# Part of the pairwise slots laid out with the batch on the partitions and summed by ScalarE, TensorE sums of six tiles

## What was changed

In each chunk the 12 fold tiles (24 slots) that join nodes 0 to 7 with six of the moving pairs become 24 "batch" tiles of one slot. There the piece of 128 batch rows is the stationary matrix and the weights are moving, so the batch lies on the partitions and eight edges of 64 numbers lie along each half of the row. VectorE multiplies by the batch-first input into `bprod`; ScalarE sums each edge by an activation over 128 x 64 with an accumulator output, 16 in a tile, 1,536 in all. These tiles have no GpSimd add and no TensorE sum. The slots are 780 as before. Sums are made for six tiles at a time (62 groups; 105 before). Spilled own tiles are 36 (20 before). Buffers for inputs shrink to make room.

```
-MOVING = 14
-MULT = 13
+MOVING = 13
+MULT = 10
+BPROD = 3
+WB = 2
+XN = 6
-TILES = 4
+TILES = 6
-OUTS = 4
+OUTS = 3
+REDUCE = 3
+BEHIND = 5
+BATCH_PAIRS = list(range(8, N // 2, 2))
+NB = CH // P
...
+    fold = [("fold", 2 * q + a, m) for q in range(1, NQ) for m in range(q) for a in range(2)
+            if m > 1 or 2 * q + a not in BATCH_PAIRS]
+    batch = [("batch", a, b) for a in BATCH_PAIRS for b in range(NB)]
     own = [("own", d, k) for d in range(NQ // 2) for k in range(3)]
     out = []
-    for i, tile in enumerate(folds):
+    for i, tile in enumerate(fold):
         out.append(tile)
-        if i % 6 == 5 and len(own) > 2:
+        if batch and 4 * i >= 48 + 11 * (24 - len(batch)):
+            out.append(batch.pop(0))
+        if len(own) > 2 and 5 * i >= 20 + 24 * (15 - len(own)):
             out.append(own.pop(0))
...
+SPILLED = [j for j, (_, (kind, d, k)) in enumerate(ALL) if kind == "own" and (k == 0 or k == 1 and d < 4)]
...
-        if FIRST_SLOT[j + 1] >= FIRST_SLOT[(g + 1) * TILES] + LAG:
+        if g < NGROUPS and v >= LAST_SLOT[SUMMED[g * TILES + TILES - 1]] + LAG:
             out.append(("sums", g))
...
+            def batch_slot(v, ch, pair, b):
...
                 for u in range(2):
                     rows = slice(64 * u, 64 * u + 64)
+                    mm = pe.matmul(ps_slot(v)[:, u, :], moving_of(ch, pair)[rows, P * b:P * b + P], wB[rows, n % WB, :],
+                                   start=True, stop=True)
                 mm.then_inc(t_ready, 1)
...
             def sums(g):
+                tiles = SUMMED[g * TILES:(g + 1) * TILES]
...
+                for i, j in enumerate(tiles):
...
+                    s = i // 2
                     for u in range(2):
+                        q = 2 * (i % 2) + u
+                        mm = pe.matmul(ps_sums(g)[32 * q:32 * q + 32, :], pick[:, 32 - 4 * s:64 - 4 * s], low_of(j)[:, u, :],
                                        start=s == 0, stop=s == TILES // 2 - 1)
...
+                elif kind == "batch":
+                    n, i = ch * NB + b, BATCHES[j]
+                    dve.wait_ge(x_nat_ready[n % XN], 16 * (n // XN + 1))
+                    if i >= BPROD:
+                        dve.wait_ge(reduced, 16 * (i - BPROD + 1))
+                    product(v, bprod[:, i % BPROD, :, :], twice(x_nat[:, n % XN, :]))
...
+            def reduce_edge(i, e):
...
+                if e == 0:
+                    act.wait_ge(prod_ready, BY_DVE[LAST_SLOT[j] + 1])
...
+                products = bprod[:, i % BPROD, e // 8, e % 8 * E:e % 8 * E + E]
+                act.activation(products, products, ACT.Copy, accum_out=b_out[:, n % 2, b, e:e + 1]).then_inc(reduced, 1)
...
+            for what, k in ORDER + [("end", FIRST_SLOT[-1] + BEHIND)] * (16 * BPROD):
                 if what == "sums":
+                    out_sums(k)
+                elif k in SPILLED_SLOTS:
+                    spill_slot(SPILLED_SLOTS.index(k))
+                if what != "sums":
+                    for _ in range(REDUCE):
+                        if edge < 16 * len(BATCH_TILES) and LAST_SLOT[BATCH_TILES[edge // 16]] + BEHIND <= k:
+                            reduce_edge(edge // 16, edge % 16)
+                            edge += 1
```

More of the change, by code:

```diff
@@ L30 @@
 WSLOTS = 6
-MOVING = 14
-MULT = 13
+MOVING = 13
+MULT = 10
 LOW = 14
 HIGH = 4
-TILES = 4
+BPROD = 3
+WB = 2
+XN = 6
+TILES = 6
 LAG = 10
 OWN = 4
+WARM = 4
+OUTS = 3
 SPILL = 2
-WARM = 4
-OUTS = 4
+REDUCE = 3
+BEHIND = 5
+BATCH_PAIRS = list(range(8, N // 2, 2))
+NB = CH // P
 def chunk_tiles():
-    folds = [("fold", 2 * q + a, m) for q in range(1, NQ) for m in range(q) for a in range(2)]
+    fold = [("fold", 2 * q + a, m) for q in range(1, NQ) for m in range(q) for a in range(2)
+            if m > 1 or 2 * q + a not in BATCH_PAIRS]
+    batch = [("batch", a, b) for a in BATCH_PAIRS for b in range(NB)]
     own = [("own", d, k) for d in range(NQ // 2) for k in range(3)]
     out = []
-    for i, tile in enumerate(folds):
+    for i, tile in enumerate(fold):
         out.append(tile)
-        if i % 6 == 5 and len(own) > 2:
+        if batch and 4 * i >= 48 + 11 * (24 - len(batch)):
+            out.append(batch.pop(0))
+        if len(own) > 2 and 5 * i >= 20 + 24 * (15 - len(own)):
             out.append(own.pop(0))
+    assert not batch
     return out + own
@@ L58 @@
 ALL = [(ch, t) for ch in range(CHUNKS) for t in CHUNK]
-NSLOT = [2 if t[0] == "fold" else 1 for _, t in ALL]
+KIND = [t[0] for _, t in ALL]
+NSLOT = [2 if kind == "fold" else 1 for kind in KIND]
 FIRST_SLOT = [sum(NSLOT[:j]) for j in range(len(ALL) + 1)]
-FOLDS = [sum(n == 2 for n in NSLOT[:j]) for j in range(len(ALL) + 1)]
+LAST_SLOT = [FIRST_SLOT[j + 1] - 1 for j in range(len(ALL))]
 VS = FIRST_SLOT[NT]
[L63 to L66, removed]
+FOLDS = [KIND[:j].count("fold") for j in range(len(ALL) + 1)]
+BATCHES = [KIND[:j].count("batch") for j in range(len(ALL) + 1)]
+BATCH_TILES = [j for j in range(len(ALL)) if KIND[j] == "batch"]
+SPILLED = [j for j, (_, (kind, d, k)) in enumerate(ALL) if kind == "own" and (k == 0 or k == 1 and d < 4)]
+SPILLED_SLOTS = [FIRST_SLOT[j] for j in SPILLED]
+SPILLS = [sum(i < j for i in SPILLED) for j in range(len(ALL) + 1)]
+BY_DVE = [v - sum(s < v for s in SPILLED_SLOTS) for v in range(FIRST_SLOT[-1] + 1)]
+W_NO = [FIRST_SLOT[j] % VS - (BATCHES[j] - BATCHES[j // NT * NT]) for j in range(len(ALL))]
+NGH = -(-(VS - len(BATCH_PAIRS) * NB) // GROUP)
+SUMMED = [j for j in range(len(ALL)) if KIND[j] != "batch"]
+PLACE = {j: i for i, j in enumerate(SUMMED)}
+NGROUPS = len(SUMMED) // TILES
+assert len(SUMMED) % TILES == 0
 OWN_EDGES = [[(0, (1, 3)), (1, (2, 3))],
@@ L76, in pairs_of @@
     kind, a, b = tile
-    return (a, a) if kind == "fold" else [(4 * a, 4 * a), (4 * a + 3, 4 * a + 3), (4 * a + 1, 4 * a + 2)][b]
+    return [(4 * a, 4 * a), (4 * a + 3, 4 * a + 3), (4 * a + 1, 4 * a + 2)][b] if kind == "own" else (a, a)
 PAIRS = list(dict.fromkeys(pair for tile in CHUNK for pair in pairs_of(tile)))
@@ L87, in pe_order @@
     out, g = [], 0
-    for j in range(len(ALL)):
-        out += [("slot", v) for v in range(FIRST_SLOT[j], FIRST_SLOT[j + 1])]
-        if FIRST_SLOT[j + 1] >= FIRST_SLOT[(g + 1) * TILES] + LAG:
+    for v in range(FIRST_SLOT[-1]):
+        out.append(("slot", v))
+        if g < NGROUPS and v >= LAST_SLOT[SUMMED[g * TILES + TILES - 1]] + LAG:
             out.append(("sums", g))
@@ L97 @@
 SLOT_AT = [p for p, (what, _) in enumerate(ORDER) if what == "slot"]
-SPILLED = [FIRST_SLOT[j] for j, (_, (kind, _, k)) in enumerate(ALL) if kind == "own" and k == 0]
-BY_DVE = [v - sum(s < v for s in SPILLED) for v in range(FIRST_SLOT[-1] + 1)]
 SUMS_AT = [p for p, (what, _) in enumerate(ORDER) if what == "sums"]
@@ L111, in edges_of @@
     kind, a, b = tile
+    if kind == "batch":
+        return [(r, 2 * a + u) for r in range(8)]
     if kind == "fold":
@@ L131, in build @@
         mult = sb("mult", [P, MULT, 2, CH])
+        x_nat = sb("x_nat", [P, XN, CH])
+        wB = sb("wB", [P, WB, CH])
         xo = sb("xo", [P, OWN, 2, CH])
@@ L135, in build @@
         high = sb("high", [P, HIGH, 2, CH])
+        bprod = sb("bprod", [P, BPROD, 2, CH])
+        b_out = sb("b_out", [P, 2, NB, 16])
         spill = sb("spill", [P, SPILL, 2, CH])
@@ L150, in build @@
         mult_ready = [sem(f"mult_ready{i}") for i in range(MULT)]
+        x_nat_ready = [sem(f"x_nat_ready{i}") for i in range(XN)]
+        wb_ready = [sem(f"wb_ready{i}") for i in range(WB)]
         own_ready = [sem(f"own_ready{i}") for i in range(OWN)]
@@ L157, in build @@
         fold_ready = sem("fold_ready")
+        reduced = sem("reduced")
         sums_done = sem("sums_done")
         sums_out = sem("sums_out")
+        b_stored = [sem(f"b_stored{i}") for i in range(2)]
         stored = [sem(f"stored{i}") for i in range(OUTS)]
@@ L178, in ps_sums, with wb_no, low_of, sums_before_low @@
             return ps[:, SUMS_AT[g] % RING, 0, :]
-        def by_spill(first, end):
-            return sum(FIRST_SLOT[first] <= v < FIRST_SLOT[end] for v in SPILLED)
+        def wb_no(ch, pair):
+            return ch * len(BATCH_PAIRS) + BATCH_PAIRS.index(pair)
+        def low_of(j):
+            return low[:, PLACE[j] % LOW, :, :]
+        def sums_before_low(j):
+            return (PLACE[j] - LOW) // TILES + 1 if PLACE[j] >= LOW else 0
         block = ctx.enter_context(nc.Block())
@@ L191, in wait_position_free, with wait_w, slot @@
                         pe.wait_ge(sums_out, i + 1)
-                    elif i in SPILLED:
-                        pe.wait_ge(spill_ready, SPILLED.index(i) + 1)
+                    elif i in SPILLED_SLOTS:
+                        pe.wait_ge(spill_ready, SPILLED_SLOTS.index(i) + 1)
                     else:
                         pe.wait_ge(prod_ready, BY_DVE[i + 1])
-            def wait_w(v):
-                if v == 0:
+            def wait_w(ch, n):
+                if ch == 0 and n == 0:
```

(180 more changed lines are left out.)

33 lines of the change are left out of this document (19 added, 14 removed).

## What the kernel has to compute

```
B, N, E = (2048, 40, 64)         # r_inputs: (2048, 40, 64) f32, param: (64, 780, 64) f32
# rowidx, colidx: all 780 pairs i < j of the 40 nodes
p = inputs[:, rowidx]
q = inputs[:, colidx]
out = jnp.einsum('bie,fie,bif->bi', p, param, q)
return out[:, None, :]
```

## The kernel as it stood

| | |
|---|---|
| time, median of 3 | 905.64 us |
| the profiled execution's own time | 906.01 us |
| its span | 904.1 us |
| granted TensorE clock, mean | 1.000 |
| PE busy, share, instructions | 898.0 us, 99%, x4808 |
| DVE | 865.9 us, 96%, x769 |
| ACT | 84.5 us, 9%, x126 |
| POOL | 883.7 us, 98%, x384 |
| chain that ended last, by engine | PE 96%; POOL 3% |
| PE idle, all waits named | 2.7 us |

### Its profile

The page is one execution under the profiler, slowest core; times in us unless marked ns, Lnnn a source line. Parts: engine busy times, 40 slices in busy tenths (PEclk is TensorE's granted clock), DMA queues, the critical chain, the costliest instruction groups (busy, mean ns, idle before and its releaser), DMA issues.

```text
span 904.1 us, 12606 instructions
## 1 busy us (share of the span) xinstructions
PE 898.0 (99%) x4808; PEld 337.3 (37%) x4808; DVE 865.9 (96%) x769; ACT 84.5 (9%) x126; POOL 883.7 (98%) x384
## 2 busy tenths in 40 slices
PE   9999999999999999999999999999999999999997
PEld 4333333333333333333333333333333333333332
DVE  7999999999999999999999999999999999999996
ACT  1000101000101000101000101010101000101001
POOL 6999999999999999999999999999999999999997
PEclk9999999999999999999999999999999999999999
DMA  9544435366643543436655444353665544535321
GB/s 354 199 170 152 158 132 177 115 221 210 217 167 128 186 151 131 164 114 226 220 194 175 135 169 153 129 170 106 244 223 173 176 139 163 187 105 187 105 97 46
DMA packets 63275, 150.77 MB, mean 167 GB/s; under 512 B 7024, under 2 KB 7280, under 8 KB 63216
## 3 DMA queue, kind: packets, MB, share of 16 engines
q1 hardware_dynamic: 47808, 121.92, 40.0%
q10 hardware_dynamic: 15408, 28.06, 8.4%
HBM read 122.42 MB, written 27.53 MB: 166 GB/s over the span
## 4 chain that ended last, share of the span: by engine, by line
PE 96%; POOL 3%; POOLq 0%; ACT 0%; issue 0%; ACTq 0%; DVE 0%
PE ps L211 74%; PE ps L231 21%; POOL low L318 3%; PE ps L241 0%; POOLq L123 0%; POOL low L314 0%; ACT o_blk L335 0%; ACT spill L329 0%; ACTq L337 0%; DVE zeros L262 0%; POOLq L313 0%; ACTq L328 0%
## 5 line engine op out<-in xcount | busy, mean ns | idle before, releaser
L318 POOL TENSOR_TENSOR low<-low,high 128x1024 f32<-128x1024 f32 x360 | 838.2, 2381 | 15.0 <-DVE high L280 14.5
L211 PE MATMUL ps<-moving,wT 64*128 64x512 f32 x3120 | 704.3, 598 | 0.4
L280 DVE TENSOR_TENSOR low<-ps,mult 128x1024 f32<-128x1024 f32 x360 | 437.1, 1214 | 27.7 <-PE ps L211 27.1
L211 PEld LDWEIGHTS ps<-moving,wT 64*128 64x128 f32 x3120 | 290.6, 186 | 414.9 <-issue 286.6
L280 DVE TENSOR_TENSOR high<-ps,mult 128x1024 f32<-128x1024 f32 x360 | 436.3, 1212 | 0.0
L231 PE MATMUL ps<-low,pick 128*32 128x512 f32 x1680 | 203.0, 598 | 1.6 <-POOL low L318 1.6
L335 ACT ACTIVATE o_blk<-ps 128x512 f32<-128x512 f32 x105 | 62.7, 597 | 759.1 <-PE ps L231 759.1
L231 PEld LDWEIGHTS ps<-low,pick 128*32 128x32 f32 x1680 | 44.2, 109 | 146.3 <-DVE low L280 67.0
L280 DVE TENSOR_TENSOR low<-ps,xo 128x1024 f32<-128x1024 f32 x40 | 48.2, 1214 | 2.1 <-PE ps L211 2.1
L314 POOL TENSOR_TENSOR low<-spill,xo 128x1024 f32<-128x1024 f32 x20 | 47.5, 2376 | 0.0
L329 ACT ACTIVATE spill<-ps 128x1024 f32<-128x1024 f32 x20 | 20.5, 1024 | 56.4 <-PE ps L211 56.4
(11 more groups left out here) (1 smaller groups left out, 0.1 us busy)
## 6 DMA issues: line engine op xcount, KB each, us to landing
wT<-w SPq DMA_DIRECT2D x155, 320.0 KB, 2.9
xo<-xd SPq DMA_DIRECT2D x60, 512.0 KB, 4.0
out<-o_blk ACTq DMA_DIRECT2D x105, 256.0 KB, 2.0
moving<-xv SPq DMA_DIRECT2D x79, 256.0 KB, 4.4
mult<-xm SPq DMA_DIRECT2D x35, 512.0 KB, 4.5
moving<-xv ACTq DMA_DIRECT2D x1, 256.0 KB, 3.4
mult<-xm SPq DMA_DIRECT2D x1, 256.0 KB, 4.0
mult<-xm ACTq DMA_DIRECT2D x1, 256.0 KB, 4.3
```

The costliest lines, as they stand in the source:

```text
L211: mm = pe.matmul(ps_slot(v)[:, u, :], wT[rows, v // GROUP % WSLOTS, v % GROUP * P:v % GROUP * P + P], moving_of(ch, pairs[u])[rows, :], st ...
L280: dve.tensor_tensor(to, ps_slot(v), by, ALU.mult).then_inc(prod_ready, 1)
L318: pool.tensor_tensor(low[:, j % LOW, :, :], low[:, j % LOW, :, :], high[:, FOLDS[j] % HIGH, :, :], ALU.add).then_inc(fold_ready, 1)
```

## Measured

The edit cost 2.1% of the run time.

The changed kernel takes 924.93 us (median of 4 runs, 924.17 to 925.25) against 905.78 us on the same chip (905.62 to 906.45): a ratio of 1.0209, 95% interval 1.0191 to 1.0226. It is 19 us slower, where 882 us was forecast.

A forecast was written before the change was run, and what follows sets the result against it. TensorE and VectorE were taken to bound the kernel in turn. VectorE's 844 us of products, 25 us in the groups and 13 us at start and end gave 882 us, range 865 to 902.

The forecast's parts named there:

- the two ends: Start and end of the kernel, outside VectorE's run of products: 13 us in the forecast's sum.
- TensorE and VectorE in turn: Bound of the kernel before: VectorE at 9.05 us per eight slots and group; TensorE, some 8.1 us, where an own tile shortens it.
- the two engines' totals: Whole changed kernel: TensorE alone needs about 865 us, VectorE 744 products at 1.135 us, 844 us.
- longer sums drain the ring: Behind six-tile groups: 3.4 us of products must cover 2.7 us sums plus 0.9 us slot; VectorE idles up to 28 us.
- The sum took 25 us for all groups: VectorE's idle time in the 62 groups of sums, entered as 25 us in the forecast total.
- VectorE's products: VectorE's work in the changed kernel: 744 products at 1.135 us, 844 us.
- The cost side: Loss from six-tile sums: VectorE idles up to 0.45 us in most of 62 groups, up to 28 us.
- VectorE's gain: VectorE has 744 products instead of 760, 16 x 1.13 = 18 us less.
- GpSimd's relief: GpSimd loses 48 adds and gains 16 products, about 74 us less of 884 us, no longer near the limit.
- TensorE's saving of 27 us: Sums on TensorE go from 105 groups (194 us) to 62 (167 us), some 27 us less.
- A row sum: One of ScalarE's 1,536 64-wide sums: guessed 0.3 us with accumulator output, 460 us with the rest, well below the span.
- The named danger: ScalarE sums at 0.5 us delay copies that free positions and product buffers: about 965 us; slower overall had chance 0.13.

## Review

### Why the prediction was wrong

The prediction was 882 us (865 to 902) and faster; the kernel takes 924.9 us against 905.8 us. The main cause is the step from four to six tiles for a group of sums. A group of six holds TensorE for 2.72 us and one of four for 1.85 us. Meanwhile VectorE has only the three products in the ring of four PSUM positions to work on. With groups of four in the otherwise unchanged new kernel the time was 891.4 us, 33.6 us less, and VectorE's waits for TensorE fell from 64.7 to 30.7 us. With groups of six as the only edit to the old kernel it was 936.9 us (one run), 31 us more. From the old kernel to the changed one, VectorE's idle time behind the groups grew by 36 us (24.4 to 60.2), its products shrank by 18 us and the two ends grew by 1 us, which is the 19 us lost.

- What bounds the kernel. The prediction said TensorE and VectorE in turn, TensorE where an own tile makes a group shorter. The traces bear that out, but in the kernel before TensorE's turns are short: 23 us of idle time of VectorE lie behind the 55 groups that come six or seven slots after the group ahead, and about 2 us behind all others. The rest is VectorE's pace: start, products at 1.14 us each, idle behind groups, and end add up to the span in both kernels (904.2 and 923.1 us). That the two engines' totals lie close (TensorE 865 us, VectorE 844 us in the forecast) says little about this, because each group of sums is a matter of who comes late, not of totals.
- The step that failed: "longer sums drain the ring ... so VectorE idles up to 0.45 us in most of the 62 groups, up to 28 us". The mechanism is the one that set the time, but its size was wrong. The prediction's own terms, 2.7 us of sums and 0.9 us for the next slot against 3.4 us of products, leave 0.2 us; the 0.45 us was not worked out from them. The time from the start of a slot to its product was put at 0.9 us, the pace of slots; the trace has 1.27 us. The three products cover 3 x 1.13 - 0.13 = 3.26 us, as the group starts only 0.13 us after the first of them began. That makes a group 2.72 + 1.27 - 3.26 = 0.73 us late. Two kinds of groups that cost more had no term: those that start late because TensorE has not caught up (12 of the 62, 1.19 us of idle time each), and those near a spilled slot, which ScalarE copies out and which holds nothing for VectorE (21 of the 62, 1.31 us each). The sum took 25 us for all groups; 60.2 us were measured. Of the 41 us between the forecast and the profiled span of 923.0 us, 35 us are this term. Another 4 us are VectorE's products (848.0 us against 844), and 2 us the two ends (14.9 against 13).
- The cost side was never set against the kernel before. Its groups were on the near side of the limit: 1.85 + 1.27 = 3.12 us against the 3.26 us that three products cover. Without a spill near, those that started in time idled 0.00 us, and 0.14 us is the mean with the late ones. The extra round of 0.87 us crosses the limit, and the mean becomes 0.80 us. Having 43 fewer groups could not make up for that.
- VectorE's gain was right. 16 products less, 18 us forecast; its busy time fell by 17.2 us. With the 20 spills of before in place of 36, the kernel took 933.5 us, so the added spills return 8.6 us of it; the other 9.2 us go into longer waits for TensorE (64.7 us with 36 spills, 55.5 with 20).
- GpSimd's relief was sized right, about 74 us forecast and 71 us measured, but by the waits it was off the path: in the kernel before, TensorE waited for GpSimd 1.6 us in all and VectorE never.
- TensorE's saving of 27 us was about right in work (its sums group fell by 30 us of busy time), but it was bought with longer bursts. The part that the batch tiles bring was worth something: with them alone, groups of four and 20 spills, the kernel took 896.0 us against 906.4 us, and VectorE's waits for TensorE fell from 29.2 to 18.8 us, where only 11 groups in place of 55 come six or seven slots after the one ahead. No run changed this spacing alone.
- ScalarE. A row sum was guessed at 0.3 us; the trace has 242 ns for the activation, with the read of the accumulator overlapped, and one such pair every 0.24 us. The named danger, 0.5 us a sum and 965 us, did not occur. With the sums left out VectorE's waits changed by 0.5 us and the time by 3.3 us (one run), which is the end of the kernel, where 16 of them (3.9 us) follow the last group.

One attempt to keep six tiles and lose the burst failed: with one slot between its three rounds the kernel took 949.6 us. Slots and rounds that alternate cost about 1.03 us each in place of 0.87, and the three rounds still lie within the reach of the same ring; VectorE's waits for TensorE rose to 80.3 us. The effects, from the four kernels with four- or six-tile groups and 20 or 36 spills: six tiles cost 37.5 us with 20 spills and 33.6 us with 36; the 16 spills give 4.6 us with groups of four and 8.6 us with groups of six.

### What to carry to other kernels

When a producer leaves a shared ring for other work, compare two times. One is the length of that burst plus the time from the start of the producer's next entry to the consumer's start on it. The other is how long the consumer can work on what the ring holds. Fewer and longer bursts are worth trying only as long as the first stays below the second. Read both from one period of the timeline, and do the same sum for the kernel before, to see on which side of the limit it stands. Entries of the ring that another engine takes count as missing, and fewer but longer bursts can cost more than many short ones.

### What the runs showed of the hardware that was not expected

- Where VectorE is waiting, it begins its product 1.25 to 1.28 us after the first matmul record of the slot (two records of 512 columns on each half) in most cases, in the kernel before, after, and with four tiles, although free slots follow each other every 0.87 us.
- The accumulator output of ScalarE costs little for 64 numbers a row: a sum every 0.24 us, against an estimate of 0.22 us for a copy of 64 numbers from the copies of 512 and 1024 numbers (597 and 1024 ns). Each activation of 242 ns is followed by a read of 188 ns that overlaps it and the next one:

```profile
457.30 0.24 ACT L416 ACTIVATE bprod<-bprod 128x64 f32<-128x64 f32 x1
...
457.45 0.19 ACT L416 ACTIVATION_READ_ACCUMULATOR bprod<-bprod 128x1 f32 x1
457.54 0.24 ACT L416 ACTIVATE bprod<-bprod 128x64 f32<-128x64 f32 x1
```

- Steps of row-half matmuls (64*128) and of column-quarter matmuls (128*32) that alternate one by one cost 0.99 to 1.06 us a step, where a further round within a burst costs 0.87 us.
